# Attention 1 of a transformer tower: the subtraction of the row maximum moves from TensorE to VectorE, with unread products beside it

**Trace summary.** The page is one execution under the profiler, slowest core; times in us unless marked ns, Lnnn a source line. Parts: engine busy times, 40 slices in busy tenths (PEclk is TensorE's granted clock), DMA queues, the critical chain, the costliest instruction groups (busy, mean ns, idle before and its releaser), DMA issues.

```text
span 573.9 us, 7512 instructions
## 1 busy us (share of the span) xinstructions
PE 510.5 (89%) x2850; PEld 397.3 (69%) x2854; DVE 374.6 (65%) x677; ACT 257.3 (45%) x457; POOL 137.8 (24%) x93
## 2 busy tenths in 40 slices
PE   3999999788889798799998979999886998999995
PEld 2666644774445355699998968696754786999995
DVE  1366779355898785686876864878355684765564
ACT  2352422127999471165553342344444625644421
POOL 0270000001478666156670004600000040000000
PEclk9999999899999799799999997999988998999998
DMA  8940000016000008910004000000394000000000
GB/s 295 300 170 0 1 2 0 0 37 294 1 0 1 1 0 326 409 62 1 0 2 148 1 0 1 1 2 1 109 438 198 1 1 1 1 0 1 1 1 23
DMA packets 5683, 40.60 MB, mean 71 GB/s; under 512 B 596, under 2 KB 1632, under 8 KB 4368
## 3 DMA queue, kind: packets, MB, share of 16 engines
q1 hardware_dynamic: 5648, 40.13, 18.0%
HBM read 39.80 MB, written 0.33 MB: 70 GB/s over the span
## 4 chain that ended last, share of the span: by engine, by line
PE 64%; DVE 17%; ACT 8%; issue 5%; POOL 4%; DMA 1%; POOLq 0%; DVEq 0%; SPq 0%; ACTq 0%
PE bank L554 19%; PE bank L583 8%; PE bank L585 8%; PE bank L584 8%; PE bank L846 3%; DVE SCR L1404 2%; POOL SCR L2727 2%; PE bank L663 2%; PE bank L611 2%; ACT SCR L2376 1%; PE bank L673 1%; PE bank L736 1%; POOL BIG L2727 1%; PE bank L1150 1%; DMA WTOK<-in_w_tok 1%
## 5 line engine op out<-in xcount | busy, mean ns | idle before, releaser
L2747 POOL TENSOR_TENSOR BIG_R<-BIG,WTOK_R 128x768 fp32r<-128x768 f32 x24 | 45.8, 1929 | 40.8 <-ACT WTOK_R L2324 31.1
L554 PE MATMUL bank<-H,PAT 128*128 128x160 f32 (+1 forms) x256 | 37.8, 304 | 2.5 <-issue 1.2
L583 PE MATMUL bank<-PAT_R,BIG_R 128*128 128x320 f32 x128 | 39.6, 309 | 0.0
L554 PEld LDWEIGHTS bank<-H,PAT 128*128 128x128 f32 (+1 forms) x256 | 35.0, 189 | 5.5 <-issue 3.4
L583 PE MATMUL bank<-WTOK_R,BIG_R 128*128 128x320 f32 x96 | 31.5, 329 | 0.4 <-DVE SCR L1770 0.4
L554 PE MATMUL bank<-WTOK,BIG 128*128 128x512 f32 x72 | 31.1, 592 | 0.0
L846 PE MATMUL bank<-SCR,SM 128*128 128x512 f32 (+1 forms) x66 | 27.9, 547 | 3.5 <-POOL SCR L2727 2.3
L585 PE MATMUL bank<-WTOK_R 128*128 128x320 f32 x96 | 30.6, 319 | 0.0
L584 PE MATMUL bank<-WTOK_R 128*128 128x320 f32 x96 | 30.6, 319 | 0.0
L1695 DVE TENSOR_TENSOR SCR<-SCR,bank 128x1280 f32<-128x1280 f32 x18 | 26.0, 1484 | 7.0 <-PE bank L829 7.0
L2376 ACT ACTIVATE SCR<-PAT 128x640 f32<-128x640 f32 x36 | 26.6, 826 | 6.8 <-PE bank L846 6.7
(11 more groups left out here) (424 smaller groups left out, 1384.4 us busy)
## 6 DMA issues: line engine op xcount, KB each, us to landing
BIG<-in_w_exp SPq DMA_DIRECT2D x2, 4608.0 KB, 13.6
BIG<-in_w_fh SPq DMA_DIRECT2D x2, 4096.0 KB, 22.9
PAT<-in_patches SPq DMA_DIRECT2D x16, 256.0 KB
PAT<-in_w_l SPq DMA_DIRECT2D x1, 4096.0 KB, 18.6
WTOK<-in_w_tok SPq DMA_DIRECT2D x1, 2304.0 KB, 15.2
PAT<-in_w_l SPq DMA_DIRECT2D x1, 2192.0 KB, 8.5
WMAM<-in_w_mam SPq DMA_DIRECT2D x1, 2048.0 KB, 18.1
WTOK<-in_w_f SPq DMA_DIRECT2D x1, 2048.0 KB, 8.0
```

The lines of the kernel that those rows point to most:

```text
L554: ins = pe.matmul(out, w[:, k, m0:m1], x[:, k] if xs is None else xs(k), start=(k == 0), stop=(k == tiles - 1))
L583: pe.matmul(out, wl, x, start=(first and k == 0), stop=False)
L2747: pool.tensor_tensor(BIG_R[:, c], BIG[:, c], exact(exp_hi[e % 2][:, at:at + PART]), ALU.subtract).then_inc(*did("w_lo"))
```

**Old kernel.**

- median of 3 runs: 575.0 us (573.35 to 575.13)
- the profiled execution's own time: 575.73 us
- its span in the profile: 573.9 us
- mean granted clock of TensorE: 0.967
- TensorE matmul busy: 510.5 us (89%), 2850 instructions
- TensorE weight loads: 397.3 us (69%)
- VectorE busy: 374.6 us (65%), 677 instructions
- ScalarE busy: 257.3 us (45%)
- GpSimd busy: 137.8 us (24%)

**Reference program.**

```python
def _L1_attn_ref(x, wq, wk, wv, wo):
    q = (x @ wq.T).reshape(b, s, H, HD).transpose(0, 2, 1, 3)
    k = x @ wk
    v = x @ wv
    q = _rope(q, cos[None, None], sin[None, None])
    k = _rope(k, cos[None], sin[None])
    scores = jnp.einsum('bhqd,bkd->bhqk', q, k) / np.float32(np.sqrt(HD))
    scores = jnp.where(causal[None, None], -jnp.inf, scores)
    w = jax.nn.softmax(scores, axis=-1)
    out = jnp.einsum('bhqk,bkd->bhqd', w, v)
    return out.transpose(0, 2, 1, 3).reshape(b, s, d) @ wo.T
```

**Patch.** The matrix "minus" and the function `shift` are gone. VectorE writes scores minus maximum into the buffer s1e in SBUF, directly behind the maxima of the same half, and ScalarE takes the exponential there in place. TensorE computes the values of half 0 earlier. At three places it runs bf16 products of the ternary weights with themselves, 512 columns each, into bank 3, which nothing reads. `reserve`, `warm` and `spare` were in the kernel before and are used in a later block.

```diff
-                        ("rel_c", L, HD1), ("rel_s", L, HD1), ("minus", 1, P)])
+                        ("rel_c", L, HD1), ("rel_s", L, HD1)])
...
-                def shift(f):
-                    top = tokens(s1m[f])
-                    pe.wait_ge(S["s1_max"], f + 1)
-                    for m in range(CT):
-                        o = take(("s1 shifted", f, m), "s1_exp", bank=4 + CT * f + m, count=2 * f + 1)
-                        for d in LAGS:
-                            ins = pe.matmul(lag1(o, d), w["minus"][:, 0], top[:, m, :, d:], start=False, stop=True,
-                                            skip_group_check=True)
-                        ins.then_inc(*fills(("s1 shifted", f, m)))
...
                 query(1)
                 scores(0)
                 keys(1)
-                shift(0)
+                values(0)
+                reserve(3)
+                warm(7)
                 scores(1)
-                values(0)
                 values(1)
-                shift(1)
+                warm(14)
                 total(0)
+                warm(4)
                 total(1)
+                spare.clear()
                 rotate([0, 1, 4, 5, 6, 7])
...
                     for d in range(1, L):
                         if d > 1:
                             dve.wait_ge(*did.latest())
-                        tt(top[:, :, :, d:], top[:, :, :, d:], lag1(sc, d), ALU.max)\
+                        tt(top[:, :, :, d:], top[:, :, :, d:], lag1(sc, d), ALU.max).then_inc(*did())
+                    dve.wait_ge(*did.latest())
+                    for d in LAGS:
+                        tt(lag1(s1e[f], d), lag1(sc, d), top[:, :, :, d:], ALU.subtract)\
                             .then_inc(*did("s1_max" if d == L - 1 else None))
...
                 def exps(f):
-                    for m in range(CT):
-                        act.wait_ge(*filled(("s1 shifted", f, m)))
-                    act_fn(s1e[f], scores1(f), ACT.Exp).then_inc(*did("s1_exp"))
+                    act.wait_ge(S["s1_max"], f + 1)
+                    act_fn(s1e[f], s1e[f], ACT.Exp).then_inc(*did("s1_exp"))
```

More of the change, by code:

```diff
@@ L2910, in layout @@
     w_l1 = [wt(wq[:, (heads + straight).reshape(-1)]), wt(wk[:, straight]), wt(wk[:, turned]), wt(np.tile(wv, (1, 8))),
-            wt(g["L1_attn_wo"].T), rep((np.cos(ang) / 4).astype(f)), rep((side * np.sin(ang) / 4).astype(f)),
-            -np.eye(P, dtype=f)]
+            wt(g["L1_attn_wo"].T), rep((np.cos(ang) / 4).astype(f)), rep((side * np.sin(ang) / 4).astype(f))]
     w_f1 = [wt(g["L3_ffn_w1_w"].T), wt(g["L3_ffn_w2_w"].T)]
```

**Estimate beforehand.** The prediction took VectorE's room in attention 1 as the bound: 2.92 us of new work against 1.78 us of pauses leaves 1.14 us. It summed 575.0 + 1.1 = 576.1 us, 8 in 10 between 573.0 and 579.0.

**After the run.** Change in run time: +0.43%.

| | before | after |
|---|---|---|
| median | 573.74 us (571.66 to 577.38, 17 runs) | 576.77 us (572.41 to 580.44, 17 runs) |
| profiled execution, span | 573.9 us | 575.6 us |
| mean granted clock | 0.967 | 0.968 |
| TensorE matmul busy | 510.5 us | 512.7 us |
| VectorE busy | 374.6 us | 377.1 us |

The ratio is 1.0043, 95% interval 1.0023 to 1.0062: 2.5 us slower, between 1.3 and 3.6 us. (The two medians are 3.0 us apart; the ratio and its interval are used from here on.) Two single executions of the same kernel spread over several microseconds, so I compare stages and not whole spans.

What follows compares the result with a forecast made beforehand.

Steps and rivals of the forecast that it cites:

- The balance of VectorE's work against its pauses: In attention 1, 2.92 us of subtractions fill 1.78 us of VectorE's pauses; the remaining 1.14 us delay the last products.
- TensorE's 5.0 us of shifts: Two TensorE runs in attention 1, 2.50 and 2.52 us, are removed; VectorE's added work still makes the end later.
- the 1.1 us less that the forecast named: In each half of attention 1, the path from maximum to exponential becomes about 1.1 us shorter.
- the 25 unread products: On TensorE in attention 1, about 0.22 us each; 14 last 3 us, end near 328 and delay nothing.
- TensorE's clock as an uncertainty: The open term: clock 1.00 up to 344 us, 0.50 to 0.52 from 345 to 352, where 6.12 us of work ran.
- the pause left before the first total: TensorE's pause near 328 to 329.4 could bring the low clock into totals and output projection: 580 us; no chance given.
- gain possible from work moving out of that stretch: Behind attention 1, a later start might move work out of the slow-clock stretch and return up to 3 us.
- the forecast's three cases: Whole kernel's time: faster by over 0.3%, chance 0.17; within 0.3%, 0.46; slower by over 0.3%, 0.37.

**Why the prediction was right: VectorE had less room than the work it was given.**

The main cause, shown for the 1.28 us that the stage grew: in attention 1 VectorE, not TensorE, sets the end of the stage once the subtractions are on it. The kernel took 576.8 us where it took 573.7, and the stage from query projection to output projection grew from 24.73 to 26.01 us, 1.28 us. With 1.5 us of unrelated VectorE work left out of the stage (the centring of the output projection's weights), the changed kernel's stage was 24.78 us and its time level with before (ratio 0.9994, interval 0.996 to 1.0028); the same left out of the kernel before changed nothing (stage 24.72 us, ratio 0.9995).

1. The balance of VectorE's work against its pauses was right. The forecast set 2.92 us of subtractions against 1.78 us of pauses and had 1.14 us left; the trace shows 1.29 us on VectorE. From one group's start to the next the maxima and the subtractions behind them take 2.87 and 2.85 us where the maxima alone took 1.36 and 1.36, so 3.00 us were added: the first subtraction waits about 0.12 us for the last maximum. Of the pauses 1.71 us could be used, because hand-overs of 0.03 to 0.04 us remain. 3.00 - 1.71 = 1.29.

2. That TensorE's 5.0 us of shifts were worth nothing was right. From the start of the maxima to the start of the exponential it took 2.99 us (320.12 to 323.11) where it took 4.13 (318.19 to 322.32), the 1.1 us less that the forecast named. But a shorter way to the exponential helps only while somebody waits for it. VectorE did so for 0.38 and 1.40 us before and then came to it after it was ready. TensorE's freed time turned into waits for VectorE and into unread products.

3. That the 25 unread products (bf16, into a bank that nothing reads) would delay nothing was right, though they cost more than the 0.22 us each of the forecast, whose own "four in 1.03 us" is 0.26: the 14 in a row took 3.19 us, 0.23 each, and the four again 1.03. After the 14 of them TensorE still waited 1.17 us for VectorE, and after the last 4 it waited 1.00 us. What the forecast lacked is what they are worth. It took TensorE's clock as an uncertainty, and held possible that the pause left before the first total would bring the low clock forward and cost 580 us; that pause came, 1.17 us long, and the clock stayed at 1.00, because the products had filled most of it. The same kernel without them took 582.0 us, not 576.8: TensorE then paused for 2.10 and 3.43 us, its granted clock fell to 0.50, the 1.2 GHz level, and 4.7 us were lost by the trace (4.3 us by the ratios of the times). Moving the subtraction of the second half alone, with no unread products, showed the same: after a pause of 3.04 us the sums over the lags took 4.13 us in place of 2.5. The page "TensorE: Matmul & The Clock Gate" of the Trainium skill, section "What's actually happening", puts it so: "the default state is throttled, and activity releases the throttle." The traces agree: with the pauses filled the granted clock stayed at 1.00 through the stage.

4. Behind attention 1, in the block with ternary weights, TensorE runs for some 7 us at the low clock before and after. The forecast held a gain possible from work moving out of that stretch, and none came. The stretch moved along with its work: the part between the output projection and the next block's query projection took 16.20 us after and 16.19 us before.

5. The size was too small, and that the forecast time came so close is in part luck. It was 576.1 us, 1.1 us added to 575.0, the median of the first three executions of the kernel before; over 17 that median is 573.7, and the same sum from there gives 574.8, where 576.8 was measured. The added time was 2.5 us (1.3 to 3.6), 0.43% (0.23 to 0.62%): the likeliest of the forecast's three cases, within 0.3%, had 0.46 and did not come; slower by over 0.3%, with 0.37, did, and the interval does not exclude the former. The stage in the trace explains 1.28 us, which is at the low end of the interval. Of the rest, TensorE's clock explains less than half. The 17 executions of the changed kernel have a mean granted clock of 0.970, the 42 of the kernel before that ran beside the experiments 0.972, which by a straight line through those 42 of time against clock (0.38 us for each 0.001) is an estimate of 0.5 us and leaves about 1.9 us at equal clock. For the changed kernel with the centring left out, the same estimate leaves 0.2 us. So the VectorE load seems to cost about 1.9 us, where the two profiled executions show 1.28; in which part of the program the other 0.6 us lies, and whether it is more than spread, stays open.

**What to carry to other kernels.**

Before moving work to another engine, count that engine's pauses between the same two events, with the place of each: work that has no input to wait for and stands in the engine's order counts as load there, whatever the engine's share of the whole span says (65% for VectorE here, and 9.39 of 10 us in the stage after the change). Then ask what the relieved engine will do with the time. If it is TensorE and its pauses grow, its clock can fall and make the remaining work slower, which here would have cost 4.7 us by the trace, against 1.28 us for the move itself. Test such a balance by leaving out an independent piece of work from both kernels: where it costs nothing, the engine was waiting.

**What the runs showed of the hardware.**

- The pauses after which TensorE's clock fell to the 1.2 GHz level within attention 1 were 2.10, 2.72, 3.04 and 3.43 us; those of 1.06, 1.35, 1.17 and 1.00 us, with other work of TensorE around them, left it at 1.00. At the low level twenty passes took 4.03 to 4.13 us in place of 2.49. A long pause is not the only thing that came before a fall: in the kernel before, the clock fell again near 345 us, after 5 us in which TensorE was busy for 2.67 us and no pause was longer than 0.7 us.
- VectorE's five subtractions, one operand in PSUM, took 1.46 us as a group and 1.38 us from the start of the group to the start of the next: a next operation that need not wait starts before the last one has ended. The four maxima, each of which waits for the one before it, took as long (1.45 us) for 640 elements per partition as the five subtractions for 960. The page "VectorE: DVE Perf Modes" of the Trainium skill, in its section on the TRN2 errata, gives an fp32 tensor_tensor add of N elements as (N+151)/0.96 ns; for the largest of these, N = 320, that is an estimate of 491 ns, and the trace has 492 ns. Summed over the five (960 elements) the formula would give 1.79 us, an estimate too high for a group that overlaps.
